# Maximum banks in new groups, and the maximum's rows turned on VectorE and moved by DMA

## The chip, the cores and the metric

The kernel runs on one core of a Trainium2 chip. The metric is the device time of the whole program in microseconds.

## The reference

Two layers, each with a gated cross-attention and a gated mixture of experts, work on 1024 query rows of 128 channels and a context of 6404 rows:

```python
x = x + jnp.tanh(g_xattn[l]) * xattn_l(layernorm(x), ctx)     # 16 heads of 8 channels
x = x + jnp.tanh(g_ffn[l]) * ffn_l(layernorm(x))              # 8 experts, 2 picked for each row
```

For each head the attention computes `softmax(q @ k.T * 8**-0.5) @ v` over all 6404 keys. Nearly all the time goes there: 2 layers x 16 heads x 1024 x 6404 scores.

## The kernel before

**Half-heads.** The work of a layer's attention is cut into 32 half-heads (a head and 512 of the 1024 queries). For each the kernel makes two passes over the keys. The maximum pass computes scores with queries on the partitions: 52 items, each 128 queries by 494 keys, go by TensorE (`max_item`, L1215) into a ring of four banks, and VectorE reduces a bank, or two neighbouring banks at once, to one or two columns of `m_part` (`max_group`, L900). When all 52 are there, `whole_max` (L908) makes the negative maximum of each query row. The score pass computes the scores again with keys on the partitions: 51 tiles of 128 keys by 512 queries (`score`, L1185, ring of three banks), whose matmul already adds the negative maximum by extra contraction rows; ScalarE takes the exponential (L718), and TensorE weighs the values with it (`weigh`, L1225).

**How the maximum reaches the scores.** The query ring `q_ring` holds rows of split queries and, from row KR = 32 on, rows that meet ones in the key ring. GpSimd (`cut_maxima`, L577) cuts the maximum into three bf16 parts, in five dependent steps. TensorE (`turn_rows`, L1170) turns them by four small matmuls with an identity, into a bank of the score ring, and ScalarE (`set_rows`, L708) copies three rows into `q_ring`. That happens behind burst 15 of the half-head before (ROWS_AT = 16).

**Order of work.** TensorE's order is written out by hand. A half-head has 17 bursts of three scores; in each burst a maximum item of a later half-head stands ahead of each score, and three weighings follow. One burst of a half-head has a fourth maximum item (FULL_BURST). `burst_items` gives the items: half-head n carries those of n + 1 from AHEAD on, and the first AHEAD of n + 2. Items of half-head 0 and the first of half-head 1 come in a first stage ahead of it, two to a burst. `item_groups` says which neighbouring banks VectorE takes together: before, in the first stage two, then in each burst first a single and then a pair, where the ring's end allows one. An item may be written when the group that holds its bank's former content is reduced.

**SP's queue.** SP issues all loads in one fixed order, with waits between. `setup` (L319) fetches the small constants and layer 0's expert weights (two requests of 2 MB, L329 and L330). `load_heads` (L446) works through the half-heads: in odd half-heads up to 27 the keys of the head after next in four groups of four DMAs (`load_keys`, L383), each group when the scores are past those keys; then the queries of half-head n + 3 (L392), then the results of the half-head before out of `o_raw` (L291, L295), and in layer 0 a piece of the mask (L352).

Of the kernel before, what the change touches and what calls it, by code (L numbers as in the profile page):

```python
# [26 lines left out]
P = 128  # L27
# [36 lines left out]
WARM = 5  # L64

# [6 lines left out]
AHEAD = 12  # L72
# [3 lines left out]
FULL_BURST = 8  # L76
ROWS_AT = 16
MPARTS = 3
# [50 lines left out]
def score_bursts(n):  # L129

    steps = [[("score", n, BURST * b + i) for i in range(BURST)] for b in range(NB)]
    if n + 1 < VH:
        steps[ROWS_AT - 1].append(("rows", n + 1, 0))
    return steps


SCORES = [("rows", 0, 0)] + [u for n in range(VH) for step in score_bursts(n) for u in step]
# [10 lines left out]
def block_kernel(nc, a, out):  # L148
    with ExitStack() as ctx:
# [61 lines left out]
        m_left = sb("m_left", [P, 2, NPAIR])  # L211
        m_cut = sb("m_cut", [P, NPAIR, MPARTS], BF16)
        ident_b = sb("ident_b", [P, P], BF16)
# [45 lines left out]
        ROW_IN, SMALL_IN = 2 * 16, 16 * 11  # L259
# [54 lines left out]
        def _(sp):  # L314
# [130 lines left out]

            def load_heads(l):  # L446

                for n in range(VH - 1):
                    if n % 2 and n // 2 + KRING < H:
                        for g, (_, c1) in enumerate(K_GROUPS):  # L450
                            sp.wait_ge(sem(f"scored{l}"), SCORE_AT["score", n, min(4 * c1, NT) - 1] + 1)
                            load_keys(l, n // 2 + KRING, g)
                    if n + QRING < VH:
                        sp.wait_ge(sem(f"scored{l}"), SCORE_AT["score", n, NT - 1] + 1)
                        load_queries(l, n + QRING)
                    move_out(l, n)
                    if l == 0 and n % 2 and n // 2 <= NFULL // MCH:
                        check_mask(n // 2)
# [4 lines left out]
            setup()  # L463
            load_heads(0)
# [10 lines left out]
                         a["w2_1"].rearrange("e (t f) d -> f (e t) d", f=P)).then_inc(sem("experts_in1"), 16)  # L475
            load_heads(1)
# [9 lines left out]
        def _(pool):  # L486
# [51 lines left out]
            def more_constants():  # L538
                link(nc.gpsimd.memset(ones_f[:, :], 1.0))
                for g in range(QG):  # L540
                    of = ident_f[32 * g:32 * g + H, 32 * g:32 * g + H].rearrange("p (h o) -> p h o", o=1).broadcast_to([H, H, HD])
                    link(nc.gpsimd.tensor_scalar(pick_h[32 * g:32 * g + H, :].rearrange("p (h d) -> p h d", d=HD), of, 1.0, 0.0, ALU.mult, ALU.add))
                for e in range(E):
                    link(nc.gpsimd.memset(rank[:, e:e + 1], float(E - e)))
                link(nc.gpsimd.tensor_tensor(pick_e[:, :], ident_f[0:2 * E, 0:E], ident_f[0:2 * E, E:2 * E], ALU.add))
                nc.gpsimd.tensor_scalar(ident_b[:, :], ident_f[:, :], 1.0, 0.0, ALU.mult, ALU.add).then_inc(sem("constants"), 1)
                pool.wait_ge(sem("constants"), 1)
# [29 lines left out]
            def cut_maxima(l, n):  # L577

                pool.wait_ge(sem("m_whole"), l * VH + n + 1)
                if n:  # L580
                    pool.wait_ge(sem(f"scored{l}"), SCORE_AT["rows", n - 1, 0] + 1)
                of, left = m_neg[:, n % 2, :], m_left[:, :, :]
                link(nc.gpsimd.tensor_scalar(m_cut[:, :, 0], of, 1.0, 0.0, ALU.mult, ALU.add))  # L583
                link(nc.gpsimd.tensor_tensor(left[:, 0, :], of, m_cut[:, :, 0], ALU.subtract))
                link(nc.gpsimd.tensor_scalar(m_cut[:, :, 1], left[:, 0, :], 1.0, 0.0, ALU.mult, ALU.add))
                link(nc.gpsimd.tensor_tensor(left[:, 1, :], left[:, 0, :], m_cut[:, :, 1], ALU.subtract))
                nc.gpsimd.tensor_scalar(m_cut[:, :, 2], left[:, 1, :], 1.0, 0.0, ALU.mult, ALU.add).then_inc(sem("m_parts"), 1)
                pool.wait_ge(sem("m_parts"), l * VH + n + 1)
# [44 lines left out]
            pool.wait_ge(sem("scored0"), SCORE_AT["score", VH - 1, NT - 1] + 1)  # L633
            nc.gpsimd.memset(q_ring[KR:KR + 32, 0:2 * HALF].bitcast(F32), 0.0).then_inc(sem("row_cleared"), 1)
            pool.wait_ge(sem("row_cleared"), 1)
# [7 lines left out]
        def _(act):  # L643
# [59 lines left out]
            def set_rows(l, unit):  # L703

                _, n, _ = unit
                off = n % QRING * HALF
                act.wait_ge(sem(f"scored{l}"), SCORE_AT[unit] + 1)
                A(q_ring[KR:ROWS_EXP, off:off + HALF], ps[KR:ROWS_EXP, e_bank(unit), :], ACT.Identity  # L708
                  ).then_inc(sem(f"exp_done{l}"), 1)

# [9 lines left out]
            def exp_all(l):  # L720

                set_rows(l, ("rows", 0, 0))
                act.wait_ge(sem(f"q_stored{l}"), 2 * 16)
                for n in range(VH):
                    for b, step in enumerate(score_bursts(n)):
                        for unit in step:
                            if unit[0] == "rows":
                                set_rows(l, unit)
                            else:
                                exp_unit(l, unit)  # L730
# [98 lines left out]
        def _(dve):  # L829
# [73 lines left out]
            def whole_max(l, n):  # L903

                dve.wait_ge(sem(f"mx_done{l}"), GROUP_OF[ITEM_AT[n, NM - 1]] + 1)
                if n > 1:
                    dve.wait_ge(sem("m_parts"), l * VH + n - 1)
                V.tensor_reduce(m_neg[:, n % 2, :], m_part[:, n % 2, :].rearrange("p (c q) -> p q c", q=NPAIR), AX.X, ALU.max, negate=True  # L908
                                ).then_inc(sem("m_whole"), 1)

            def maxima(l):
                dve.wait_ge(sem("constants"), 1)
                for g, (i, m) in enumerate(GROUPS):
# [178 lines left out]
        def _(pe):  # L1092
# [69 lines left out]
            def turn_rows(l, n):  # L1162

                unit = ("rows", n, 0)
                if SCORE_AT[unit] >= EB:
                    pe.wait_ge(sem(f"exp_done{l}"), SCORE_AT[unit] - EB + 1)
                pe.wait_ge(sem("m_parts"), l * VH + n + 1)
                pe.wait_ge(sem("constants"), 1)
                for p in range(NPAIR):
                    mm = pe.matmul(ps[KR:KR + MPARTS, e_bank(unit), P * p:P * p + P], m_cut[:, p, :], ident_b[:, :], start=True, stop=True)  # L1170
                mm.then_inc(sem(f"scored{l}"), 1)

            def score(l, unit, masked):
# [7 lines left out]
                if t == 0:  # L1181
                    pe.wait_ge(sem(f"exp_done{l}"), SCORE_AT["rows", n, 0] + 1)
# [5 lines left out]
            def max_item(l, item, masked, side=1):  # L1188
# [12 lines left out]
                if l and side == 0 and i == 0:  # L1201
                    pe.wait_ge(sem("row_cleared"), 1)
# [44 lines left out]
            def attention(l, masked):  # L1247
                for i, pair in enumerate(BURSTS[:len(FIRST_ITEMS) // 2]):
# [14 lines left out]
                    if i == NM // 2 + 2:  # L1263
# [4 lines left out]
                        turn_rows(l, 0)  # L1268
                for n in range(VH):
                    for b, items in enumerate(burst_items(n)):  # L1270
# [16 lines left out]
                        if b == ROWS_AT - 1 and n + 1 < VH:  # L1287
                            turn_rows(l, n + 1)
# [191 lines left out]
```

## Time and profile before

| what | value |
|---|---|
| median of 3 runs | 2469.12 us (2462.61 to 2488.66) |
| the profiled execution's own time | 2462.14 us |
| its span from the first to the last instruction | 2460.3 us |
| TensorE, VectorE, ScalarE busy | 97%, 86%, 77% of the span |
| mean granted TensorE clock | 0.975 |

The busy shares are means over stages: the two attention stages lie at about 93 to 1113 us and 1329 to 2334 us of the span; between and behind them stand the experts. Matmuls are pipelined and their ends are modelled, so TensorE's share is an upper one. Of each instruction the profile has a start and a duration, and instructions of one engine can overlap.

### The profile page before, as it was taken

How to read it: one execution, taken by the hardware profiler on the slowest of the kernel's cores; microseconds unless marked ns; L12 is line 12 of the kernel's file. 1: busy time of each engine (PE TensorE's matmuls, PEld its weight loads, DVE VectorE, ACT ScalarE, POOL GpSimd, SP SyncE). 2: the span in 40 equal slices, each digit the busy share in tenths (PEclk: the TensorE clock that was granted, in tenths of full speed). 3: DMA queues.
4: the chain of work that ended last, by engine and by line, in shares of the span. 5: the costliest groups of instructions: out<-in, count | busy, mean ns of one | idle time of the engine just before them, and what ended most of it. 6: DMA issues, size and time to landing. Idle time of an engine off the chain costs nothing.

```text
span 2460.3 us, 80478 instructions
## 1 busy us (share of the span) xinstructions
PE 2386.2 (97%) x34129; PEld 1382.7 (56%) x34129; DVE 2117.0 (86%) x2861; ACT 1887.5 (77%) x3594; POOL 150.9 (6%) x409
## 2 busy tenths in 40 slices
PE   8899999999999999987988999999999999999989
PEld 3556566655565655544444655655555565555543
DVE  4799999999999999954347999999999999999354
ACT  4588888888888888854333888888888888888822
POOL 4200000000000000001000000000000000000000
PEclk9999999999999999998996999999999999999989
DMA  4311111111110000021001000000000000000000
GB/s 179 116 45 45 45 45 45 45 45 45 45 45 34 34 34 34 5 110 43 12 22 55 34 34 34 34 34 33 33 33 33 33 33 33 33 33 13 3 1 9
DMA packets 43042, 99.49 MB, mean 40 GB/s; under 512 B 7060, under 2 KB 19640, under 8 KB 42424
## 3 DMA queue, kind: packets, MB, share of 16 engines
q1 hardware_dynamic: 41192, 93.97, 10.6%
q8 instruction: 270, 4.42, 0.8%
q14 instruction: 92, 0.75, 0.1%
q10 hardware_dynamic: 1488, 0.34, 0.1%
HBM read 77.11 MB, written 15.74 MB: 38 GB/s over the span
## 4 chain that ended last, share of the span: by engine, by line
PE 54%; DVE 42%; DMA 1%; POOL 1%; issue 1%; ACT 0%; SPq 0%; ACTq 0%; DVEq 0%; POOLq 0%
DVE m_part L900 41%; PE ps L1215 20%; PE ps L1225 17%; PE ps L1348 4%; PE ps L1185 4%; PE ps L1356 4%; PE ps L1139 1%; PE ps L1106 1%; PE ps L1170 1%; PE ps L1368 1%; PE ps L1238 1%; DMA w_att<-in_wq 0%; DMA k_parts<-k_ring 0%; PE ps L1324 0%; PE ps L1148 0%
## 5 line engine op out<-in xcount | busy, mean ns | idle before, releaser
L900 DVE TENSOR_REDUCE m_part<-ps 128x1 f32<-128x494 f32 (+1 forms) x2464 | 1954.1, 846 | 92.7 <-PE ps L1215 69.5
L718 ACT ACTIVATE probs<-ps 128x512 f32<-128x512 f32 (+1 forms) x3264 | 1711.1, 597 | 274.4 <-PE ps L1185 253.2
L1185 PE MATMUL ps<-q_ring,k_ring 35*128 35x512 f32 x3264 | 1190.1, 453 | 0.5 <-ACT probs L718 0.4
L1215 PE MATMUL ps<-k_ring,q_ring 33*128 33x494 f32 x3328 | 1160.7, 447 | 18.6 <-DVE m_part L900 12.6
L1225 PE MATMUL ps<-probs,v_all 128*9 128x128 f32 x26112 | 919.0, 274 | 0.0
L1215 PEld LDWEIGHTS ps<-k_ring,q_ring 33*128 33x128 f32 x3328 | 522.0, 186 | 511.3 <-DVE m_part L900 288.9
L1225 PEld LDWEIGHTS ps<-probs,v_all 128*9 128x9 f32 x26112 | 605.2, 90 | 294.9 <-issue 248.5
L1185 PEld LDWEIGHTS ps<-q_ring,k_ring 35*128 35x128 f32 x3264 | 524.6, 184 | 40.4 <-ACT q_ring L708 22.8
L583 POOL TENSOR_SCALAR m_cut<-m_neg 128x4 bf16<-128x4 f32 x64 | 12.9, 202 | 1874.0 <-DVE m_neg L908 1873.9
L771 ACT ACTIVATE probs<-ps,b_col 128x512 f32<-128x512 f32 x32 | 20.3, 684 | 66.9 <-PE ps L1348 66.9
L1020 DVE TENSOR_TENSOR probs<-big,ps 128x512 f32<-128x512 f32 x40 | 25.0, 682 | 43.1 <-ACT probs L759 25.0
L1033 DVE SCALAR_TENSOR_TENSOR probs<-ps,b_col,probs 128x512 f32<-128x512 f32 x32 | 23.9, 747 | 42.3 <-PE ps L1348 42.3
L1348 PE MATMUL ps<-big,ctx_t 128*128 128x512 f32 x128 | 60.2, 615 | 0.0
L1356 PE MATMUL ps<-probs,big 128*128 128x512 f32 x128 | 59.2, 605 | 0.6 <-DVE probs L1020 0.6
L1348 PE MATMUL ps<-big 128*128 128x512 f32 x128 | 59.2, 609 | 0.0
L759 ACT ACTIVATE big<-ps,b_col 128x512 f32<-128x512 f32 x40 | 27.4, 687 | 40.0 <-PE ps L1348 38.5
L925 DVE RECIPROCAL den_t<-den_t 128x256 f32<-128x256 f32 x2 | 3.5, 1753 | 56.9 <-DMA o_t<-o_raw 56.9
L708 ACT ACTIVATE q_ring<-ps 3x512 fp32r<-3x512 f32 x64 | 37.7, 589 | 16.5 <-PE ps L1170 15.0
L675 ACT ACTIVATE v_all<-ps 128x512 f32<-128x512 f32 (+1 forms) x26 | 15.2, 583 | 44.5 <-PE ps L1139 44.5
L1348 PEld LDWEIGHTS ps<-big,ctx_t 128*128 128x128 f32 x128 | 25.1, 198 | 31.5 <-issue 31.5
L1348 PEld LDWEIGHTS ps<-big 128*128 128x128 f32 x128 | 25.0, 197 | 31.2 <-issue 31.2
L1020 DVE TENSOR_TENSOR probs<-probs,ps 128x512 f32<-128x512 f32 x24 | 15.1, 682 | 28.5 <-ACT big L759 28.5
(147 smaller groups left out, 691.7 us busy)
## 6 DMA issues: line engine op xcount, KB each, us to landing
k_ring<-k_parts SPq DMA_DIRECT2D x372, 96.0 KB
k_ring<-k_parts SPq DMA_DIRECT2D x124, 112.2 KB
q_ring<-q_parts SPq DMA_DIRECT2D x240, 32.0 KB
big<-in_mask_t SPq DMA_DIRECT2D x10, 640.0 KB, 8.2
k_parts<-k_ring SPq DMA_DIRECT2D x12, 512.0 KB, 3.6
k_parts<-big SPq DMA_DIRECT2D x12, 512.0 KB, 3.2
o_t<-o_raw SPq DMA_DIRECT2D x254, 4.0 KB
big<-in_w SPq DMA_DIRECT2D x1, 2048.0 KB, 10.0
```

The costliest lines, as they stand in the source:

```text
L708: A(q_ring[KR:ROWS_EXP, off:off + HALF], ps[KR:ROWS_EXP, e_bank(unit), :], ACT.Identity).then_inc(sem(f"exp_done{l}"), 1)
L718: A(kept(n, t)[0:k, :], ps[0:k, e_bank(unit), :], ACT.Exp, scale=SCALE).then_inc(sem(f"exp_done{l}"), 1)
L759: A(h0_ring[u % H0], ps[:, u % 4, :], ACT.Gelu_apprx_tanh, bias=b1_col[:, 0, e * 4 + t:e * 4 + t + 1]).then_inc(sem("act_done0"), 1)
L900: V.tensor_reduce(m_part[:, n % 2, j:j + m], ps[:, i % MB:i % MB + m, 0:MW], AX.X, ALU.max).then_inc(sem(f"mx_done{l}"), 1)
L1020: V.tensor_tensor(hg_ring[:, u % 8, :], h0_ring[u % H0], ps[:, 6 + half, :], ALU.mult).then_inc(sem("gated0"), 1)
L1106: pe.matmul(ps[:, bank + c % 2, 0:w], w_att[:, l, 1, :], ctx_t[:, HALF * c:HALF * c + w], start=True, stop=True).then_inc(sem(f"k_proj{l}" ...
L1139: mm = pe.matmul(ps[0:width(t), v_bank(l, c), P * (t % 4):P * (t % 4) + P], ctx_t[:, P * t:P * t + width(t)], w_att[:, l, 2, :], start=Tru ...
L1185: pe.matmul(bank, k_ring[0:ROWS_EXP, koff:koff + P], q_ring[0:ROWS_EXP, qoff:qoff + HALF], start=not masked, stop=True).then_inc(sem(f"sco ...
L1215: pe.matmul(bank, q_ring[row:row + ROWS_MAX, qoff:qoff + P], k_ring[row:row + ROWS_MAX, koff:koff + MW], start=not masked, stop=True).then ...
L1225: mm = pe.matmul(ps[32 * g:32 * g + VW, 7, 0:QGW], v_all[:, t, h, :], kept(n, t)[:, QGW * g:QGW * g + QGW], start=(t == 0), stop=(t == NT ...
L1348: pe.matmul(ps[:, t, :], w1[:, e, P * t:P * t + P], x_t[:, HALF * half:HALF * half + HALF], start=True, stop=True).then_inc(sem(f"hidden{l ...
L1356: mm = pe.matmul(ps[:, 4 + half, :], w2[:, e, t, :], hg_ring[:, n % 8, :], start=(e == 0 and t == 0), stop=False)
```

## The change

The groups of banks change: the first stage takes singles only; behind it a burst begins with a pair where its first bank stands at ring place 0 or 2, and all others are singles. AHEAD goes from 12 to 15 and the burst with four items from 8 to 2. The way of the maximum into `q_ring` is new. GpSimd makes two float32r parts, high and low, in two steps (`m_hl`). VectorE transposes the 128x32 square in 32x32 blocks into `m_rows`, two groups after the whole maximum. SP moves the first eight partitions of each block (two parts by four query tiles) by four DMAs into the two rows KR + 1 and KR + 2 of `q_ring`. The first score of a half-head waits for these DMAs. `turn_rows`, `set_rows`, ROWS_AT, the identity in bf16 and the clearing of row KR between the layers go.

```diff
-AHEAD = 12
+AHEAD = 15
-FULL_BURST = 8
-ROWS_AT = 16
-MPARTS = 3
+FULL_BURST = 2
+ROWS_GROUP = 3
+TURN_AFTER = 2
+SQUARE = 32
...
-        first = k >= len(FIRST_ITEMS) // 2
+        pair = k >= -(-len(FIRST_ITEMS) // 2) and i % MB in PAIR_AT
         while left:
-            two = left > 1 and not first and i % MB != MB - 1 and ITEMS[i][0] == ITEMS[i + 1][0]
+            two = left > 1 and pair
             out.append((i, 2 if two else 1))
-            i, left, first = i + out[-1][1], left - out[-1][1], False
+            i, left, pair = i + out[-1][1], left - out[-1][1], False
...
+            def move_maxima(l, n):
+
+                sp.wait_ge(sem("m_turned"), l * VH + n + 1)
+                off = n % QRING * HALF
+                rows = q_ring[KR + 1:KR + 1 + PARTS, off:off + HALF].rearrange("a (p x) -> a p x", p=NPAIR)
+                for b in range(P // SQUARE):
+                    sp.dma_start(rows[:, :, SQUARE * b:SQUARE * b + SQUARE].bitcast(F32),
+                                 m_rows[SQUARE * b:SQUARE * b + PARTS * NPAIR, n % 2, :]).then_inc(sem("rows_in"), 16)
...
                 for n in range(VH - 1):
-                    if n % 2 and n // 2 + KRING < H:
-                        for g, (_, c1) in enumerate(K_GROUPS):
+                    keys_left = n % 2 and n // 2 + KRING < H
+                    for g, (_, c1) in enumerate(K_GROUPS):
+                        if g == ROWS_GROUP:
+                            move_maxima(l, n + 1)
+                        if keys_left:
...
             setup()
+            move_maxima(0, 0)
             load_heads(0)
...
+            move_maxima(1, 0)
             load_heads(1)
...
+                of, high, low = m_neg[:, n % 2, :], m_hl[:, n % 2, 0:NPAIR], m_hl[:, n % 2, NPAIR:2 * NPAIR]
+                link(nc.gpsimd.tensor_scalar(high, of, 1.0, 0.0, ALU.mult, ALU.add))
+                nc.gpsimd.tensor_tensor(low, of, high.bitcast(F32), ALU.subtract).then_inc(sem("m_low"), 1)
...
+            def turn_maxima(l, n):
+
+                dve.wait_ge(sem("m_low"), l * VH + n + 1)
+                if l * VH + n > 1:
+                    dve.wait_ge(sem("rows_in"), MAX_IN * (l * VH + n - 1))
+                V.transpose(m_rows[:, n % 2, :], m_hl[:, n % 2, :].bitcast(F32)).then_inc(sem("m_turned"), 1)
...
                         whole_max(l, n)
+                        turn_at[min(g + TURN_AFTER, len(GROUPS) - 1)] = n
+                    if g in turn_at:
+                        turn_maxima(l, turn_at[g])
...
                 if t == 0:
-                    pe.wait_ge(sem(f"exp_done{l}"), SCORE_AT["rows", n, 0] + 1)
+                    pe.wait_ge(sem("rows_in"), MAX_IN * (l * VH + n + 1))
```

## Rows read from the trace of the kernel before

**Rows 1.** Page: busy us, share of the span, instructions, by engine.
```profile
PE 2386.2 (97%) x34129; PEld 1382.7 (56%) x34129; DVE 2117.0 (86%) x2861; ACT 1887.5 (77%) x3594; POOL 150.9 (6%) x409
```

**Rows 2.** VectorE in order of time: start us, us, instructions that follow each other.
```profile
617.65 1.18 DVE L900 TENSOR_REDUCE m_part<-ps 128x2 f32<-128x988 f32 x1
618.86 0.25 DVE L908 TENSOR_REDUCE m_neg<-m_part 128x4 f32<-128x52 f32 x1
619.02 1.76 DVE L900 TENSOR_REDUCE m_part<-ps 128x1 f32<-128x494 f32 x2
619.60 1.75 DVE L900 TENSOR_REDUCE m_part<-ps 128x2 f32<-128x988 f32 x2
...
650.16 0.24 DVE L908 TENSOR_REDUCE m_neg<-m_part 128x4 f32<-128x52 f32 x1
```

**Rows 3.** Groups by form, whole span: count, busy us, mean ns of one, idle before.
```profile
L900 DVE TENSOR_REDUCE m_part<-ps 128x2 f32<-128x988 f32 x864 | 1017.7, 1181 | 53.5 <-PE ps L1215 41.4 <-POOL ident_b L546 11.6
L900 DVE TENSOR_REDUCE m_part<-ps 128x1 f32<-128x494 f32 x1600 | 1009.0, 666 | 39.2 <-PE ps L1215 28.1
...
L708 ACT ACTIVATE q_ring<-ps 3x512 fp32r<-3x512 f32 x64 | 37.7, 589 | 16.5 <-PE ps L1170 15.0
```

**Rows 4.** The chain that ended last, 580 to 595 us: start us, us, what.
```profile
585.29 0.42 PE ps L1215
...
586.98 0.42 PE ps L1215
...
592.55 0.21 PE ps L1170 x4
```

**Rows 5.** TensorE in order of time: first scores of half-heads 0 and 17.
```profile
92.55 0.50 PE L1185 MATMUL ps<-q_ring,k_ring 35*128 35x512 f32 x1
...
594.79 0.49 PE L1185 MATMUL ps<-q_ring,k_ring 35*128 35x512 f32 x1
```

**Rows 6.** GpSimd in order of time, behind the whole maximum at 618.86.
```profile
619.53 0.20 POOL L584 TENSOR_TENSOR m_left<-m_neg,m_cut 128x4 f32<-128x4 f32 x1
```

**Rows 7.** SP's requests in order of time: start us, us to issue, count.
```profile
99.92 0.83 SPq L330 DMA_DIRECT2D big<-in_w  x1
...
565.88 2.69 SPq L291 DMA_DIRECT2D o_t<-o_raw  x4
...
570.03 26.55 SPq L383 DMA_DIRECT2D k_ring<-k_parts  x16
```

**Rows 8.** The chain that ended last, at the end of layer 1's attention.
```profile
2336.17 1.99 DMA o_t<-o_raw
```

**Rows 9.** Windows: length, busy by engine, PEclk, DMA share of sixteen engines, GB/s.
```profile
572.60:580.00 7.40, 7.40 (x123) 4.33 (x121) 7.39 (x11) 6.37 (x13) 0.00 (x0) 1.00 0.14 55
580.00:588.00 8.00, 7.92 (x127) 4.61 (x125) 7.95 (x12) 6.77 (x13) 0.12 (x1) 1.00 0.14 52
588.00:595.00 7.00, 6.99 (x122) 4.38 (x122) 6.83 (x9) 6.28 (x13) 0.88 (x5) 1.00 0.13 52
```

**Rows 10.** DMA requests by line: count, KB of one, median us from issue to landing.
```profile
big<-in_w SPq DMA_DIRECT2D x1, 2048.0 KB, 10.0
...
b_col<-in_bk SPq DMA_DIRECT2D x1, 0.5 KB, 2.2
b_col<-in_bq SPq DMA_DIRECT2D x1, 0.5 KB, 6.3
...
big<-in_w SPq DMA_DIRECT2D x1, 0.5 KB, 16.6
```

**Rows 11.** Windows at two gaps of TensorE and what follows: columns as in rows 9.
```profile
30.20:32.00 1.80, 0.34 (x3) 0.03 (x2) 1.27 (x2) 1.36 (x3) 1.63 (x3) 1.00 0.12 47
32.00:36.00 4.00, 4.00 (x19) 2.11 (x19) 3.20 (x3) 1.44 (x3) 1.31 (x2) 1.00 0.49 177
43.70:45.60 1.90, 0.18 (x3) 0.10 (x1) 1.19 (x1) 1.90 (x4) 0.68 (x1) 0.99 0.11 40
45.60:52.40 6.80, 6.61 (x17) 3.27 (x16) 1.19 (x1) 3.17 (x6) 6.60 (x4) 0.50 0.21 80
```

More of the change, by code:

```diff
@@ L64 @@
 WARM = 5
+PAIR_AT = 0, 2
 LEAD = 3
@@ L129, in score_bursts @@
 def score_bursts(n):
[L131 to L137, printed above, removed]
+    return [[("score", n, BURST * b + i) for i in range(BURST)] for b in range(NB)]
+SCORES = [u for n in range(VH) for step in score_bursts(n) for u in step]
 SCORE_AT = {u: n for n, u in enumerate(SCORES)}
@@ L210, in block_kernel @@
         m_neg = sb("m_neg", [P, 2, NPAIR])
-        m_left = sb("m_left", [P, 2, NPAIR])
-        m_cut = sb("m_cut", [P, NPAIR, MPARTS], BF16)
-        ident_b = sb("ident_b", [P, P], BF16)
+        m_hl = sb("m_hl", [P, 2, SQUARE], F32R)
+        m_rows = sb("m_rows", [P, 2, SQUARE])
         w_att = sb("w_att", [P, 2, 4, C])
@@ L258, in block_kernel @@
         CTX_CHUNKS = [(0, 2 * HALF), (2 * HALF, 6 * HALF), (6 * HALF, TK)]
-        ROW_IN, SMALL_IN = 2 * 16, 16 * 11
+        ROW_IN, SMALL_IN, MAX_IN = 2 * 16, 16 * 11, (P // SQUARE) * 16
         K_IN, Q_IN, OUT_IN = 4 * 16, 4 * 16, (QG + 2) * 16
@@ L579, in cut_maxima @@
                 pool.wait_ge(sem("m_whole"), l * VH + n + 1)
[L580 to L588, printed above, removed]
+                if l * VH + n > 1:
+                    pool.wait_ge(sem("m_turned"), l * VH + n - 1)
+                of, high, low = m_neg[:, n % 2, :], m_hl[:, n % 2, 0:NPAIR], m_hl[:, n % 2, NPAIR:2 * NPAIR]
+                link(nc.gpsimd.tensor_scalar(high, of, 1.0, 0.0, ALU.mult, ALU.add))
+                nc.gpsimd.tensor_tensor(low, of, high.bitcast(F32), ALU.subtract).then_inc(sem("m_low"), 1)
+                pool.wait_ge(sem("m_low"), l * VH + n + 1)
             def add_out_bias(l):
@@ L720, in exp_all @@
             def exp_all(l):
-                set_rows(l, ("rows", 0, 0))
                 act.wait_ge(sem(f"q_stored{l}"), 2 * 16)
@@ L726, in exp_all @@
                         for unit in step:
[L727 to L730, printed above, removed]
+                            exp_unit(l, unit)
                         if n and b == 0:
@@ L1160, in queries @@
                               start=True, stop=True).then_inc(sem(f"q_proj{l}"), 1)
[L1162 to L1171, printed above, removed]
             def score(l, unit, masked):
@@ L1200, in max_item @@
                     pe.wait_ge(*query_in(l, n))
-                if l and side == 0 and i == 0:
-                    pe.wait_ge(sem("row_cleared"), 1)
                 if half == 0 and (l or h):
@@ L1247, in attention @@
             def attention(l, masked):
-                for i, pair in enumerate(BURSTS[:len(FIRST_ITEMS) // 2]):
+                for i, pair in enumerate(BURSTS[:-(-len(FIRST_ITEMS) // 2)]):
                     c, late = i // 2, i % 2
@@ L1286, in attention @@
                                 weigh(l, n - 1, BURST * (NB - 1) + i)
-                        if b == ROWS_AT - 1 and n + 1 < VH:
-                            turn_rows(l, n + 1)
                         if n == 0 and 0 < b < 6:
```

18 lines of the change are left out of this document (5 added, 13 removed).

## The prediction

> **What bounds the kernel now.** I read the page's busy lines first, then single instructions on VectorE and the groups by form, then TensorE's chain, SP's requests and the DMA windows, last the clock. VectorE is busy for 2117 of 2460 us [rows 1], so the stage decides. Inside attention one half-head (17 score bursts, 52 maximum items) repeats every 31.30 us, the distance of two whole-maximum reductions [rows 2]. Is that VectorE's own work? A reduction of one bank lasts 666 ns, of two 1181 ns [rows 3], but they overlap: a single and the pair behind it are over in 1.76, so the pair began 0.58 after the single; the pair and the single behind it take 1.75, so the pair holds the engine 1.75 - 0.66 = 1.09 [rows 2]. 1600 singles and 864 pairs ran [rows 3]; 64 pairs belong to the two first stages, so 26 singles and 13 pairs make a half-head: 26 x 0.58 + 13 x 1.09 = 29.25, and 0.16 for the whole maximum [rows 2]. Of 31.30 some 1.9 us are lost waiting for banks. TensorE is close behind: an unstalled burst goes from 585.29 to 586.98 [rows 4], 1.69 us, and 17 of them with a fourth item (0.33, from the steps of such a burst) make 29.1.
>
> **The grouping.** Before, a burst's third item may be written only when the whole pair of the burst before it is reduced, and one single (0.58) covers the bank's way back through TensorE, where the matmul alone lasts 0.49 [rows 5]. After, a pair stands first, and at ring places 0 and 2 only; every bank comes back with at least two singles' worth (1.16) still to reduce. So I expect VectorE not to wait inside a half-head. The price is fewer pairs: counted from the new lists, 245 pairs and 1107 singles in the 1597 items behind the first stage, 8 pairs and 36 singles for 52: 8 x 1.09 + 36 x 0.58 = 29.6. Add the whole maximum's 0.16 and its wait for the last reduction, 0.12 (1.21 from the pair at 617.65 to the whole maximum, against 1.09 [rows 2]).
>
> **The transpose** is new on VectorE and no row has one. From below it is the whole maximum's 0.16, a reduction of more elements in a row; from above twice that reduction's full 0.25 [rows 2], a drain and a refill, so 0.5. I take 0.2, nearer the small one, as the rows are short. Its wait for POOL is hidden: POOL's second step ends 0.87 after the whole maximum began [rows 6], and VectorE has two groups (1.16) to do first; without that cover it would cost about 0.7. **A half-head that nothing else holds up takes 29.6 + 0.16 + 0.12 + 0.2 = 30.1 us**, 1.2 less than now (0.9 to 1.25 with the bounds of the transpose).
>
> **What goes at no price:** the four turning matmuls (0.21 us [rows 4]), ScalarE's 64 copies of 589 ns [rows 3] and three of POOL's five steps. VectorE's reductions hide them all; had TensorE been the bound, 0.2 a half-head would be the gain. POOL's clearing of the ring's row lay beside the stage between. AHEAD 15 brings the whole maximum one burst earlier, and moves three items from the last half-head into two more bursts of the first stage; in layer 1 I cost that at 0, between 3 less and 4 more.
>
> **The rows' way.** Four DMAs for each of 64 half-heads go onto SP's queue, 0.67 each to issue (2.69 for four of this size [rows 7]), and their landing now releases the half-head's first score. Alone a small DMA lands 1.99 after its issue [rows 8]. The half-head of the rows stretches from 563.49 (594.79 [rows 5] less 31.30) and its whole maximum is at 618.86 - 31.30 = 587.56, 24.1 after the start. One burst earlier and turned 1.5 later is still about 24; 2.7 of issue and 2.0 of landing make 28.7 of 30.1: in time, where nothing else is in the queue.
>
> In odd half-heads 1 to 27 of each layer (28 in all) SP also fetches the next head's keys. The first request is at 570.03 [rows 7], 6.5 after the start. The keys then keep a share of 0.13 to 0.14 of the DMA engines busy, two of sixteen, at 52 to 55 GB/s without a break [rows 9]. The first three groups, twelve requests of 96 KB (1.18 MB), need 7.4 x 55 + 8 x 52 + 7 x 52 KB from 572.6, which is until 595. So group 2 lands 31.5 after the half-head's start or up to 1.2 later, and the rows are issued behind it. The queue keeps its order: a 0.5 KB bias alone landed after 2.2 us, the next, issued behind a 64 KB weight, after 6.3 [rows 10]. With 0.6 for four small transfers behind the keys (0.1 to 1.0) the rows land at 32.7 (31.6 to 33.7); the next half-head wants them at 30.1. **TensorE waits 2.6 us (1.5 to 3.6)**, in order, with the burst's second and third maximum items queued behind the waiting score. VectorE has at most four banks in hand, and TensorE, at 29.1, can't make it up, so I pass the wait on whole. A keyed half-head takes 32.7, 1.4 more than now.
>
> The Trainium skill's "DMA: Bandwidth & Descriptors" (Queues, rings and completion order) says that each DMA engine takes the descriptors of SP's ring in the order of the ring. The trace agrees so far, with 6.3 against 2.2 us; by that rule the wait is the full one, and by a queue that let the rows past the keys the sum would be the first rival's.
>
> **The clock.** A stretch of 1.9 us in which TensorE had 0.18 of work was followed by 6.8 us at half clock; one of 1.8 with 0.34 was not [rows 11]. A wait of 2.6 is longer than both. A fall costs at most 6.8 / 2 less the 1.0 by which TensorE is faster than VectorE, 2.4, and at least nothing. I take 1.0 for each keyed half-head, as some waits will not bring a fall and part of the slow time lies inside the wait.
>
> **The first rows of layer 0** are issued behind the whole setup, whose last request, an expert weight of 2 MB, goes out at 99.92 [rows 7] and lands 16.6 later (its row lists it with 0.5 KB), at 116.5; the one ahead of it took 10.0 [rows 10]. The first score stands at 92.55 now [rows 5]. With 0.6 for the rows it moves to 117.1: +24.5 (23 to 26). TensorE stands still for that long and restarts at half clock: +2.5 (0 to 3.4, half of 6.8). In layer 1 the weights go out earlier and land before the score, in the cover of the first stage; without it 5 us.
>
> **The sum**, against the profiled execution's own 2462.1 (7 under the median shown, 0.5 under the lowest run): 34 free half-heads x -1.2 = -41; 28 keyed x (+1.4 + 1.0) = +67; the start +27. Together +53: **2515 us**, slower. About 1%, 25 us, is what a measurement can tell from no change.
>
> **The rivals.**
> First, faster: the rows land ahead of the keys, as such small transfers may pass them. For it: fourteen of sixteen engines carry no keys. Against it: the order of landings. Then all 62 steps gain 1.2: -74 + 27, 2415; 2388 if the first rows pass the weights too. It decides from a landing under 30.1 after the start. Chance 0.17.
> Second, the same wait with no fall of the clock: -41 + 39 + 27, 2487; with a wait of 1.9 and no slow restart 2466. For it: the gap that lowered nothing. Chance 0.30, of it 0.20 within 1%, 0.10 slower.
> Third, the grouping does not do what it says: a pair at the head waits for two banks at once, and VectorE loses as much as now. Free half-heads stay at 31.3, the rows at 32.7 hold up keyed ones by 1.4: 28 x 1.4 + 27 = +66, 2528. Against it: the cover of 1.16. Chance 0.10.
> The forecast, waits with the clock falling in part: 0.43, its own range 2500 to 2570 (at the top a wait of 3.4 and 2.0 of clock: -41 + 28 x 4.2 + 29).
>
> Faster 0.17; within 1% 0.20; slower 0.43 + 0.10 + 0.10 = 0.63. The range takes in all but the first rival: from 2455 (a wait of 1.6, no fall, the start at its lower bound) to 2570.
>
> **What would show it.** Whole maxima 30.1 apart after free half-heads and 33 to 34 after keyed ones; TensorE's first score of every second half-head released by a DMA into the query ring, 2 to 3 us late, 28 times; half clock behind some of these; the first score near 117; reductions without gaps in free half-heads. I am wrong if all distances are alike, if the first score comes before 100, or if VectorE still waits inside a free half-head.

## The result: slower by half, and the profile after

The changed kernel takes **3662.15 us**, median of 4 runs (3657.06 to 3694.36), against 2474.96 us for the kernel before in the same comparison: a ratio of **1.481, 95% interval 1.471 to 1.492**. The prediction was 2515 us, 2455 to 2570. The profiled execution took 3694.36 us, with a mean granted clock of 0.557 (0.975 before).

The page of the changed kernel: busy us by engine, the granted clock in 40 slices, and the shares of the chain that ended last.

```profile
PE 3612.9 (98%) x33893; PEld 1934.8 (52%) x33893; DVE 2169.7 (59%) x3299; ACT 1861.4 (50%) x3530; POOL 110.1 (3%) x216
...
PEclk8555555555555555557888555555555555555559
...
PE 94%; DVE 2%; SPq 1%; DMA 1%; issue 0%; ACT 0%; POOL 0%; ACTq 0%; DVEq 0%; POOLq 0%
```

VectorE's busy time has hardly moved (2117.0 in [rows 1]), TensorE's has grown by 1227 us, and TensorE is now the whole chain. The clock row says why: 5 is half speed, and it covers nearly all of both attention stages. The groups of the same page show it for each instruction (count, busy us, mean ns, idle before):

```profile
L894 DVE TENSOR_REDUCE m_part<-ps 128x1 f32<-128x494 f32 (+1 forms) x2838 | 1994.4, 755 | 1225.2 <-PE ps L1207 1211.9
...
L1179 PE MATMUL ps<-q_ring,k_ring 35*128 35x512 f32 x3264 | 1755.3, 668 | 19.4 <-DMA q_ring<-m_rows 19.0
L1207 PE MATMUL ps<-k_ring,q_ring 33*128 33x494 f32 x3328 | 1724.8, 656 | 8.6 <-DVE m_part L894 7.9
L1217 PE MATMUL ps<-probs,v_all 128*9 128x128 f32 x26112 | 1564.6, 405 | 0.0
```

A score lasts 668 ns on average (0.49 at full clock [rows 5]). TensorE's waits for the rows come to 19.0 us in the whole run; VectorE's idle time, 53.5 + 39.2 before [rows 3], is now 1225.2, nearly all for TensorE's maximum items. So the waits themselves are small, and what follows them is not. Windows over the four stretches (columns as in [rows 9]):

```profile
97.30:111.70 14.40, 0.00 (x0) 0.00 (x0) 0.00 (x0) 0.00 (x0) 0.00 (x0) 0.50 0.93 289
150.00:1680.00 1530.00, 1530.00 (x15356) 828.71 (x15345) 947.38 (x1385) 811.16 (x1562) 44.85 (x76) 0.50 0.07 24
1967.80:2039.40 71.60, 68.82 (x1126) 42.83 (x1128) 65.16 (x100) 55.70 (x106) 0.78 (x4) 1.00 0.06 23
2039.50:3590.00 1550.50, 1540.56 (x15321) 836.30 (x15314) 916.48 (x1363) 815.35 (x1567) 11.37 (x58) 0.50 0.05 18
```

Read PE busy against the length, then PEclk. In the first line TensorE stands still for the first rows of layer 0, behind the expert weights. In the second it is busy for 1530.00 of 1530.00 us and still gets 0.50, which is 1.2 GHz of 2.4. The third line is layer 1 before its first wait, at full clock. TensorE in order of time shows what ends it:

```profile
2035.38 0.48 PE L1207 MATMUL ps<-k_ring,q_ring 33*128 33x494 f32 x1
2038.12 0.47 PE L1179 MATMUL ps<-q_ring,k_ring 35*128 35x512 f32 x1 [2.25 <-DMA q_ring<-m_rows]
...
2038.97 1.06 PE L1217 MATMUL ps<-probs,v_all 128*9 128x128 f32 x24
...
2041.54 1.47 PE L1217 MATMUL ps<-probs,v_all 128*9 128x128 f32 x24
```

The score at 2038.12 is the first of layer 1's third half-head, the first one behind a half-head that fetches keys. It waits 2.25 us for the rows. The next weighings take 1.06 and then 1.47 us in place of 0.84, as the clock falls between them, and it stays down for 1553 us, to 3592.5. SP's requests explain the wait as the prediction did:

```profile
2011.90 16.42 SPq L381 DMA_DIRECT2D k_ring<-k_parts  x12
2029.45 2.61 SPq L450 DMA_DIRECT2D q_ring<-m_rows  x4
```

Twelve key requests stand ahead; the four rows, issued from 2029.45, release the score 8.7 us later. Ahead of that wait, at full clock, VectorE does in layer 1 what was expected of it:

```profile
1997.27 0.25 DVE L902 TENSOR_REDUCE m_neg<-m_part 128x4 f32<-128x52 f32 x1
1997.44 1.75 DVE L894 TENSOR_REDUCE m_part<-ps 128x2 f32<-128x988 f32 x2
1999.11 0.20 DVE L910 STREAM_TRANSPOSE m_rows<-m_hl 128x32 f32<-128x32 f32 x1
1999.24 6.31 DVE L894 TENSOR_REDUCE m_part<-ps 128x1 f32<-128x494 f32 x9
```

The next whole maximum starts at 2027.38, 30.11 later; the transpose lets the next reduction begin after 0.13. At half clock whole maxima are 50.9 apart.

**Where 1231.8 us of span come from** (3692.1 less 2460.3), by the first scores of the half-heads: the first score of layer 0 19.2 later (111.78 against 92.55 [rows 5]); layer 0 from its first half-head to its last +609.6 (1583.9 against 974.3); the stage between the layers +15.4; layer 1 +565.6 (1541.3 against 975.7); the last half-head and what follows +22.0.

### The profile page after: what moved, and what is told of

It is laid out like the page before. It is cut to its first block, busy times and chain, and to the rows that moved or that the text cites. A ratio compares the mean times of both kernels' runs of the same rounds, so it can differ in the third digit from the quotient of the medians.

```text
span 3692.1 us, 80440 instructions
## 1 busy us (share of the span) xinstructions
PE 3612.9 (98%) x33893; PEld 1934.8 (52%) x33893; DVE 2169.7 (59%) x3299; ACT 1861.4 (50%) x3530; POOL 110.1 (3%) x216
## 4 chain that ended last, share of the span: by engine, by line
PE 94%; DVE 2%; SPq 1%; DMA 1%; issue 0%; ACT 0%; POOL 0%; ACTq 0%; DVEq 0%; POOLq 0%
PE ps L1207 42%; PE ps L1217 40%; PE ps L1179 4%; PE ps L1337 3%; PE ps L1345 2%; DVE m_part L894 1%; PE ps L1144 1%; PE ps L1111 1%; SPq L450 0%; PE ps L1357 0%; PE ps L1230 0%; DMA k_parts<-k_ring 0%; DMA w_att<-in_wq 0%; DMA q_ring<-m_rows 0%; SPq L381 0%
## 5 line engine op out<-in xcount | busy, mean ns | idle before, releaser
L894 DVE TENSOR_REDUCE m_part<-ps 128x1 f32<-128x494 f32 (+1 forms) x2838 | 1994.4, 755 | 1225.2 <-PE ps L1207 1211.9
L1179 PE MATMUL ps<-q_ring,k_ring 35*128 35x512 f32 x3264 | 1755.3, 668 | 19.4 <-DMA q_ring<-m_rows 19.0
L1207 PE MATMUL ps<-k_ring,q_ring 33*128 33x494 f32 x3328 | 1724.8, 656 | 8.6 <-DVE m_part L894 7.9
L1217 PE MATMUL ps<-probs,v_all 128*9 128x128 f32 x26112 | 1564.6, 405 | 0.0
L1217 PEld LDWEIGHTS ps<-probs,v_all 128*9 128x9 f32 x26112 | 813.4, 121 | 922.2 <-ACT probs L716 637.7
L1207 PEld LDWEIGHTS ps<-k_ring,q_ring 33*128 33x128 f32 x3328 | 892.9, 308 | 563.0 <-DVE m_part L894 264.4
L1179 PEld LDWEIGHTS ps<-q_ring,k_ring 35*128 35x128 f32 x3264 | 880.2, 308 | 40.7 <-DMA q_ring<-m_rows 17.1
L595 POOL TENSOR_SCALAR m_hl<-m_neg 128x4 fp32r<-128x4 f32 x64 | 12.3, 193 | 3118.0 <-issue 2477.5
L1111 PE MATMUL ps<-ctx_t,w_att 128*128 128x512 f32 (+1 forms) x52 | 33.4, 731 | 9.8 <-DVE big L866 9.8
L707 ACT ACTIVATE o_raw<-ps 128x128 f32<-128x128 f32 x64 | 17.8, 278 | 40.2 <-PE ps L1217 40.2
```

What stands on the lines that cost most here:

```text
L894: V.tensor_reduce(m_part[:, n % 2, j:j + m], ps[:, i % MB:i % MB + m, 0:MW], AX.X, ALU.max).then_inc(sem(f"mx_done{l}"), 1)
L1111: pe.matmul(ps[:, bank + c % 2, 0:w], w_att[:, l, 1, :], ctx_t[:, HALF * c:HALF * c + w], start=True, stop=True).then_inc(sem(f"k_proj{l}" ...
L1179: pe.matmul(bank, k_ring[0:ROWS_EXP, koff:koff + P], q_ring[0:ROWS_EXP, qoff:qoff + HALF], start=not masked, stop=True).then_inc(sem(f"sco ...
L1207: pe.matmul(bank, q_ring[row:row + ROWS_MAX, qoff:qoff + P], k_ring[row:row + ROWS_MAX, koff:koff + MW], start=not masked, stop=True).then ...
L1217: mm = pe.matmul(ps[32 * g:32 * g + VW, 7, 0:QGW], v_all[:, t, h, :], kept(n, t)[:, QGW * g:QGW * g + QGW], start=(t == 0), stop=(t == NT ...
```

## The experiments

**One wait in the kernel before.** Nothing of the change is in this kernel; TensorE is held once, in burst 3 of half-head 11, for moves of the results that are under way anyway.

```diff
+                        if l == 0 and n == 11 and b == 3:
+                            pe.wait_ge(sem("o_moved"), OUT_IN * 11)
                         for i in range(max(BURST, len(items))):
```

> The kernel before, with one more wait on TensorE: ahead of burst 3 of half-head 11 of layer 0 it waits for the DMAs that carry away the results of half-head 10, which land some 8 us after that half-head began, so TensorE stands for about 2.4 us, once. Nothing else is changed. Theory: that one wait brings the clock down and it does not come back until the maxima of layer 0 end: 20 half-heads x 19.6 = +390, about 2860 us. Rival, as I had predicted: half clock for about 7 us and back, 2465 to 2470 us.

Measured: **2883.82 us** (before 2463.79). The instruction that waited, and the windows before and behind it:

```profile
464.17 0.78 PE L1215 MATMUL ps<-k_ring,q_ring 33*128 33x494 f32 x1 [2.11 <-DMA den_t<-o_raw]
```

```profile
464.20:1477.90 1013.70, 1013.70 (x10143) 553.56 (x10144) 635.54 (x788) 544.38 (x1043) 38.09 (x109) 0.50 0.07 22
109.20:464.10 354.90, 351.79 (x5824) 211.63 (x5822) 344.56 (x448) 306.33 (x592) 25.62 (x60) 1.00 0.16 52
```

One stand-still of 2.11 us, and the clock is at half for the 1014 us that are left of layer 0; half-heads go from 31.3 to 51.3 us. Layer 1, without a wait, runs at full clock. So one wait, with nothing of the change, brings the loss that each layer of the changed kernel shows.

**A shorter wait at the same place.** The same wait, placed behind the scores of that burst, ahead of its weighing.

```diff
+                        if l == 0 and n == 11 and b == 3:
+                            pe.wait_ge(sem("o_moved"), OUT_IN * 11)
                         if n == 0 and b == 0:
                             for _ in range(6):
                                 keep_warm()
```

> The kernel before with the same one wait as in the run of 2883.8 us, in burst 3 of half-head 11 of layer 0, but placed behind that burst's scores and maximum items and ahead of its weighing, so that TensorE stands still for about 0.9 us instead of 2.1. Theory (only a wait near 2 us and over lowers the clock): 2465. Rival (any wait beyond the usual 0.4 us does): 2860 to 2885, as with the longer wait.

Measured: 2471.45 us (before 2468.33). TensorE in order of time, then the window behind it:

```profile
446.83 0.84 PE L1225 MATMUL ps<-probs,v_all 128*9 128x128 f32 x24 [1.22 <-DMA den_t<-o_raw]
```

```profile
447.00:520.00 73.00, 72.79 (x1210) 43.75 (x1203) 70.71 (x92) 62.78 (x122) 4.93 (x11) 1.00 0.13 44
```

A wait of 1.22 us costs its 1.2 us (that half-head takes 32.5 in place of 31.3) and nothing more, as the second rival counts a wait without a fall.

**Both waits for rows taken away, as I thought.** ROWS_GROUP 2 puts the rows ahead of the keys' group 2; the first rows go ahead of the groups 1 to 3 of head 1, and so ahead of the weights.

```diff
-ROWS_GROUP = 3
+ROWS_GROUP = 2
...
                         load_keys(0, 1, g)
+                move_maxima(0, 0)
...
             setup()
-            move_maxima(0, 0)
```

> The changed kernel, but the rows' DMAs are issued ahead of the keys' third group (ROWS_GROUP 2), and the first rows of layer 0 ahead of the last three groups of the first keys and of the whole setup, so neither waits behind another load. Theory: it is the two waits of TensorE that bring the clock down, and a fallen clock does not come back by itself inside attention. Without the waits the clock stays up, every half-head takes 30.1 us, 62 x -1.2 = -74 and 3 later at the start: about 2390 us. Rival: the new stream (singles, no turning matmuls) can't hold the full clock even without a wait: it falls somewhere in each layer, 50.9 us a half-head behind that, 2700 to 3650 us. Second rival: the groups are no better than before: 2460.

Measured: **3030.75 us**, ratio 1.232 (1.228 to 1.236). Layer 1 came out as hoped, 30.1 from its second half-head on (its first took 34.0); layer 0 did not. Its windows, SP's requests, and the score that waited:

```profile
128.80:1651.10 1522.30, 1521.47 (x15236) 823.27 (x15237) 939.01 (x1371) 805.84 (x1551) 44.48 (x74) 0.50 0.07 24
1937.90:2900.40 962.50, 957.27 (x16295) 612.20 (x16291) 920.27 (x1409) 861.28 (x1659) 12.14 (x62) 1.00 0.09 31
```

```profile
113.40 0.84 SPq L328 DMA_DIRECT2D big<-in_w  x1
120.47 6.27 SPq L451 DMA_DIRECT2D q_ring<-m_rows  x4
```

```profile
129.63 0.76 PE L1179 MATMUL ps<-q_ring,k_ring 35*128 35x512 f32 x1 [2.74 <-DMA q_ring<-m_rows]
```

The first rows were free of the weights; the **second** half-head's rows now stood behind them. One wait of 2.74 us was left, and it cost layer 0 its clock for 1522 us. The edit had not taken away the cause, only moved it by a half-head.

**The rows earlier, the start as it is.** ROWS_GROUP 2 alone, first once, then in several runs.

```diff
-ROWS_GROUP = 3
+ROWS_GROUP = 2
```

> The changed kernel with ROWS_GROUP 2 alone: rows ahead of the keys' third group; layer 0's first rows still behind the expert weights. Theory: layer 0 is at half clock from its first score on (the standstill at 98 to 111 us), 50.9 a half-head; layer 1 has no wait any more, keeps its clock and takes 30.1: 3660 less 29 x 20.8, about 3055 us. Rival (the keys' wait is not what brought layer 1 down): layer 1 falls as well, about 3650.

Measured: **2443.59 us**, far from what I expected. I had taken it from the profile of the changed kernel that the wait at layer 0's start costs that layer its clock. Here the same wait came (14.9 us), and the clock came back behind it:

```profile
124.00:144.40 20.40, 6.74 (x73) 3.79 (x73) 3.02 (x4) 3.15 (x6) 0.00 (x0) 0.50 0.63 200
144.50:1086.40 941.90, 935.47 (x15854) 597.77 (x15852) 925.35 (x1417) 836.56 (x1612) 45.09 (x76) 1.00 0.12 39
```

> The kernel of the single look with 2443.6 us (rows ahead of the keys' group 2, first rows still behind the expert weights) once more, several times. There the clock came back 6.8 us after the 14.9 us wait at the start of layer 0; in the changed kernel, after the same wait and with the same instructions behind it, it did not. Theory A (whether it comes back there is not set by the kernel): runs of about 2415 to 2445 and of about 3050 beside each other. Theory B (something of the earlier rows brings it back each time): all runs between 2410 and 2450.

Measured: 2432.93 us (2427.32 to 2435.5, 4 runs), ratio 0.985 (0.981 to 0.989). No run fell in five, so theory A found nothing for it in this kernel. With the keyed waits gone the change is 1.5% faster, the late start included; the half-heads take 30.1 in both layers, all but the first and the last two of each.

**The changed kernel once more.** The same kernel, for a second profile.

> The changed kernel itself once more, for a second profile. In the first one layer 0 was at half clock from the wait for its first rows on, so it cannot show which wait costs layer 0 its clock. The other runs of this kernel were 31 to 37 us shorter, which is about what two half-heads cost at half clock (2 x 20.8 less the slow bursts until the clock is back). Theory: near 3660; the clock comes back after the first rows' wait, as it did with the rows requested earlier, and falls for good at the third half-head's first score, the first behind a half-head that fetches keys, after a wait of about 2.3 us, as in layer 1. Rival (the wait for the first rows costs layer 0 its clock): 3690, half clock from about 97 on.

Measured: 3642.15 us. Its windows:

```profile
114.70:128.60 13.90, 0.00 (x0) 0.00 (x0) 0.00 (x0) 0.00 (x0) 0.00 (x0) 0.50 0.95 298
135.20:195.20 60.00, 57.91 (x1015) 37.55 (x1011) 57.70 (x88) 50.68 (x97) 0.79 (x4) 1.00 0.07 25
196.60:1664.00 1467.40, 1467.40 (x14715) 793.26 (x14703) 906.06 (x1324) 778.09 (x1498) 44.06 (x72) 0.50 0.07 24
...
2012.50:2350.30 337.80, 337.80 (x3392) 182.86 (x3393) 209.32 (x306) 179.78 (x347) 2.35 (x12) 0.50 0.06 20
2350.40:2391.30 40.90, 39.46 (x678) 25.22 (x670) 39.91 (x62) 34.99 (x68) 0.78 (x4) 1.00 0.10 36
```

```profile
195.37 0.47 PE L1179 MATMUL ps<-q_ring,k_ring 35*128 35x512 f32 x1 [2.13 <-DMA q_ring<-m_rows]
```

The clock was back at 135 and fell for good behind the third half-head's wait of 2.13 us, as in layer 1. So two profiles of one kernel lose layer 0 at different waits: in the first at the start already, here at the first keyed half-head. The other runs of this kernel, 31 to 37 us under the first, fit the second pattern; of these only the times are on record. The last two lines hold something else: in layer 1 the clock once came back with nothing added, after 338 us, and the next keyed wait (2.85 us, at 2392.78) took it away again.

**More work for TensorE at half clock.** The kernel of 3030.75 us, with eight keep-warm groups in each of bursts 1 to 8 of half-head 6. Such a group is four small matmuls on zeros; the kernel itself has some in the first six bursts of each layer, and nowhere else in the attention.

```diff
+                        if l == 0 and n == 6 and 0 < b < 9:
+                            for _ in range(8):
+                                keep_warm()
                         if n == 0 and 0 < b < 6:
```

> The kernel of 3030.8 us, whose clock falls at the second half-head of layer 0 and stays down for 1522 us, with eight more keep-warm groups (32 small matmuls on zeros) in each of bursts 1 to 8 of half-head 6 of layer 0, some 18 us of TensorE work at half clock; nothing of the result changes. Theory (the half clock holds itself: the attention's stream alone does not bring it back, more TensorE work does, and a clock that is back stays): half-heads 7 to 31 take 30.1 instead of 50.9, 3031 + 18 - 25 x 20.8 = 2529. Rival (the clock is held down through the attention whatever TensorE does): 3050.

Measured: **2538.65 us**. TensorE in order of time:

```profile
408.87 1.47 PE L1217 MATMUL ps<-probs,v_all 128*9 128x128 f32 x24
410.12 1.74 PE L1236 MATMUL ps<-neg_i,zeros 128*9 128x256 bf16 x32
...
412.89 0.84 PE L1217 MATMUL ps<-probs,v_all 128*9 128x128 f32 x24
```

Behind the first of the eight added sets a weighing takes 0.84 again, not 1.47; the clock stays at full for the 764 us to the end of layer 0. So the half clock is not imposed by the stage: the attention's own stream left it where it was for 263 us, and it rose 1.4 us after the first added set began. One run alone does not rule out a rise by chance; the next has more sets.

**The same in the changed kernel.** Its waits stay; the eight groups stand in burst 1 of every even half-head from 2 on.

```diff
+                        if n and n % 2 == 0 and b == 1:
+                            for _ in range(8):
+                                keep_warm()
                         if n == 0 and 0 < b < 6:
```

> The changed kernel, waits and all, with eight more keep-warm groups (32 small matmuls on zeros) in burst 1 of every even half-head from 2 on in both layers, that is after each of the 28 waits for rows behind keys. Theory (the wait itself is as small as its 2.3 us; what costs the time is that the clock does not come back alone): each keyed half-head costs the wait of 2.3, two bursts at half clock (2 x 1.2) and 1.7 or less for the added matmuls, so 30.1 + 6 = 36, 5 over that of before; 2466 + 28 x 5 - 34 x 1.2 + 25 = 2590, between 2540 and 2640. Rival (the clock is not to be brought back in this kernel, or falls again at once): 3600 or more.

Measured: 2968.71 us, between both. The waits of TensorE for the rows (us in all, times, longest), and windows:

```profile
PE ps L1179 <- DMA q_ring<-m_rows: 70.2, 22, 15.9
```

```profile
190.60:197.30 6.70, 6.70 (x91) 3.74 (x90) 2.92 (x4) 3.36 (x7) 0.00 (x0) 0.50 0.15 57
197.40:255.30 57.90, 56.74 (x963) 35.95 (x963) 57.41 (x88) 50.66 (x97) 3.72 (x5) 1.00 0.12 39
323.70:436.20 112.50, 111.56 (x1147) 61.22 (x1149) 66.12 (x96) 57.46 (x111) 3.68 (x5) 0.50 0.08 28
```

One wait is the start's; the other 21, 54.3 us together, are keyed ones of 2.6 us on average, and the clock fell behind each of the 21. Behind 12 of them it was back within the same half-head (the first window line: 6.8 us), behind 9 only at the set two half-heads later (the third: some 112 us). In these nine cases that next set, with no wait just ahead of it, lifted the clock nine times of nine. All 21 returns came 0.7 to 3.2 us after a set began, so they are no chance. 9 x 2 half-heads x 20.8 = 374, and with the 2590 expected 2964. That is closer than the sum deserves, as seven of the 28 waits in it, 5 us each, did not come; but the mechanism stands, and what I had wrong is that one set does it each time.

**The grouping alone.** The kernel before with the new groups, AHEAD 15 and FULL_BURST 2, and the old way of the row.

```diff
-AHEAD = 12
+AHEAD = 15
-FULL_BURST = 8
+FULL_BURST = 2
...
-        first = k >= len(FIRST_ITEMS) // 2
+        pair = k >= -(-len(FIRST_ITEMS) // 2) and i % MB in PAIR_AT
```

> The kernel before with the new groups, AHEAD and four-item burst alone; the rows still go by turning matmuls and ScalarE's copy. Theory (VectorE bound, no wait inside): 29.6 + 0.16 + 0.12 = 29.9 us a half-head, 62 x -1.4 = -87 and two longer first stages: about 2380 us, clock up throughout. Rival: the turning matmuls and the copy of 0.6 us leave a gap that VectorE feels, 0.3 to 0.6 a half-head: 2400 to 2415. Second rival: the groups alone bring nothing: 2460; or the stream without VectorE's waits loses the clock: over 2700.

Measured: 2436.03 us, ratio 0.988 (0.984 to 0.991). Half-heads take 30.55, not 29.9. A wait of one half-head says where most of the rest is:

```profile
PEld ps L1186 <- ACT q_ring L709: 0.4, 1, 0.4
```

TensorE's first score waits 0.4 us for ScalarE's copy of the turned row, once in each half-head (22.6 us over 62), and VectorE, which has no slack left for it with the new groups, loses it: it is busy for 296.74 of 300 us from 300 to 600, against 299.65 in the next run below, which has the new way. The new way takes 30.1, so turning the row on VectorE is worth 0.45 a half-head. The rest of the shortfall lies outside the half-heads: in this profile the first score came at 114.18 and the stage between the layers took 11 us longer.

**A version without waits: where do the weights go?** Three places for layer 0's two expert weights, in the kernel of 3030.75 us.

```diff
             def setup():
...
-                sp.dma_start(w1_0, a["w1_0"].rearrange("e d f -> d e f")).then_inc(sem("experts_in0"), 16)
-                sp.dma_start(w2_0.rearrange("p e t d -> p (e t) d"),
...
             load_heads(0)
+            sp.dma_start(w1_0, a["w1_0"].rearrange("e d f -> d e f")).then_inc(sem("experts_in0"), 16)
+            sp.dma_start(w2_0.rearrange("p e t d -> p (e t) d"),
...
```

> The changed kernel with both rows' waits mended: the rows of the maxima are requested ahead of the keys' group 2, the first rows ahead of the keys' groups 1 to 3 of head 1, and layer 0's two expert weights only after the attention of layer 0, so that neither the first nor the second rows stand behind them. Theory (a wait of some 2 us in the attention costs the clock for the rest of that layer; without one it stays): no fall, 62 half-heads at 30.1 instead of 31.3, 2463.8 - 62 x 1.2 = 2390, between 2380 and 2415 by how the clock stands in the first 100 us. Rival (the clock falls for another reason that comes with the change, as the fuller VectorE or the transposes): layer 0 at 50.9 us for a half-head again, 3000 or more.

Measured: **2414.81 us**, ratio 0.980 (0.976 to 0.984). No fall, and 30.1 in all half-heads of both layers but the first and the last two. The missing 20 us lie between the layers, 288 us against 262, where VectorE waits for stores that now stand behind the weights (waits: us in all, times, longest):

```profile
DVE big L878 <- DMA k_parts<-big: 26.2, 1, 26.2
```

Next, the two weights at the start of half-head 24.

```diff
                 for n in range(VH - 1):
+                    if l == 0 and n == 24:
+                        sp.dma_start(w1_0, a["w1_0"].rearrange("e d f -> d e f")).then_inc(sem("experts_in0"), 16)
+                        sp.dma_start(w2_0.rearrange("p e t d -> p (e t) d"),
...
```

> The kernel of 2414.8 us with layer 0's two expert weights requested at the start of half-head 24, which fetches neither keys nor a piece of the mask, instead of behind layer 0's last rows. There they stood ahead of the stores of layer 1's keys, and VectorE waited 26.2 us for those, once. The two weights landed 8.5 us each in an idle queue, so they are in before that half-head's rows are requested, 24 us after its start. Theory: the stage between the layers goes back to some 270 us from 288 (its 262 of before, two more bursts of first items, and the clock's variation), 2414.8 - 18 = 2397, between 2388 and 2405. Rival (the weights hold up the rows of that half-head, and the clock falls for the last seven half-heads): 2397 + 7 x 20.8 = 2540.

Measured: 2534.3 us, ratio 1.028 (1.024 to 1.032). The rival's number, to 6 us: SP's requests and the score that waited.

```profile
844.00 9.88 SPq L456 DMA_DIRECT2D big<-in_w  x1
860.79 8.00 SPq L448 DMA_DIRECT2D q_ring<-m_rows  x4
```

```profile
870.95 0.76 PE L1180 MATMUL ps<-q_ring,k_ring 35*128 35x512 f32 x1 [3.00 <-DMA q_ring<-m_rows]
```

I had taken 8.5 us for a weight from an idle queue; here keys were still in it, and the rows were held. One wait of 3.00 us cost the last seven half-heads 20.8 each. Last, the weights apart.

```diff
-                    if l == 0 and n == 24:
+                    if l == 0 and n == 29:
                         sp.dma_start(w1_0, a["w1_0"].rearrange("e d f -> d e f")).then_inc(sem("experts_in0"), 16)
+                    if l == 0 and n == 30:
                         sp.dma_start(w2_0.rearrange("p e t d -> p (e t) d"),
...
```

> The kernel of 2414.8 us with layer 0's two expert weights apart: the first requested at the start of half-head 29, the second at that of half-head 30, behind which no keys are left in the queue (in half-head 24 they stood behind keys until about 845, and its rows landed 10.0 us after their issue). The rows of half-head 31 have some 8 to 12 us to spare. Theory (no wait of 2 us in the attention, no fall, and the stores of layer 1's keys no longer behind the weights): the stage between the layers back to about 272 us from 288, 2399, between 2388 and 2410. Rival (the second weight still holds up rows or VectorE at the end of layer 0): 2415 or more; with a fall there up to 2440.

Measured: **2411.26 us** (2399.62 to 2428.44, 6 runs), ratio **0.975 (0.969 to 0.981)**. The stage between the layers went from 288 to 276, and VectorE's wait for the stores from 26.2 to 13.7, but in this profile layer 0's first score came 11 us later (108.95 against 97.56), as the first 100 us vary by the clock. I had expected 2399, 2410 at most. Of the two versions none is shown to be the better; both beat the kernel before by some 2%, and the changed kernel by a third.

## Why the prediction was wrong, step by step

**VectorE as the bound, the grouping, the transpose: right where the clock is full.** A free half-head was to take 30.1; layer 1's one free half-head took 30.11, and every one without waits 30.1. Reductions follow each other without gaps (VectorE is busy for 299.65 of 300 us in the kernel of 2414.81 us), and the third rival, that the grouping does nothing, falls with that.

**What goes at no price: wrong, with no effect on the sum.** I priced the turning matmuls and ScalarE's copies at nothing. With the new groups and the old row, half-heads take 30.55: the copy is not hidden. The changed kernel has neither, so its 30.1 came out.

**The rows' way: right for each wait, wrong in their number.** 2.6 us (1.5 to 3.6) were said for the wait behind the keys; 2.25 and 2.13 came at the first ones, and 2.6 is the average over the 21 (2.03 to 3.04). The queue kept its order: behind twelve key requests the rows landed 8.5 us after their issue, 0.14 ahead of the score, and ahead of group 2 they landed 3.6 after it. By the Trainium skill's "DMA: Bandwidth & Descriptors" (Queues, rings and completion order) each DMA engine takes the descriptors of a ring in the ring's order; the trace agrees. But the count, 28 waits, was wrong: at half clock a half-head lasts 50.9 us, the rows are 5 to 8 us early, and no wait comes while the clock is down. The changed kernel's first profile has two waits in all.

**The first rows of layer 0: the way right, the numbers outside their bounds.** A first score at 117.1 was said, 24.5 later than before (23 to 26) after a standstill as long; 111.78 and 128.70 were seen, 19.2 and 36.2 later, behind waits of 16.75 and 15.35. Both came 15.9 us after the issue of the second weight, near the 17.2 that the sum had (16.6 + 0.6); but that request went out at 95.92 and 112.82, not at 99.92. The 2.5 for a restart at half clock is of the right size where the clock came back, 6.4 us behind the wait's end in the second profile: that half-head took 33.9, against 31.1 in the kernel of 2414.81 us, which has no such wait. In the first it did not come back in that layer, and there this term failed as the next one did.

**The clock: the step that failed.** "A fall costs at most 6.8 / 2 less the 1.0 by which TensorE is faster than VectorE, 2.4, and at least nothing. I take 1.0 for each keyed half-head". The condition was right, as a wait over 2 us did lower the clock. The price was not: it was 20.8 us for every half-head up to the end of the layer (50.9 less 30.1), some 600 us for one fall. I took the length of the slow time, 6.8 us, from the stage ahead of the attention [rows 11], and carried it to a stage with another stream of work. What should have been asked is what, in the attention, brings the clock back. In the kernel before, the keep-warm groups stand in the first six bursts of a layer and in no other half-head; that was in the code, and I did not use it. The Trainium skill's "TensorE: Matmul & The Clock Gate" (HAM oscillation — how this bites in real kernels) describes a loop in which each wait for a DMA lowers the clock and the transition is paid once per wait. That is what my term priced. The runs differ: paid once, and then for up to 1553 us of unbroken work, and the measurement decides.

So the sum had the right sign and the wrong size by a factor of 23: +53 said, against 1232 between the two profiled executions (3694.36 less 2462.14). The second rival, the wait without a fall, was seen only at 1.22 us, in the kernel before. The first rival's condition, rows ahead of the keys, was made by ROWS_GROUP 2: 2432.93 against the 2415 that it named.

**What stays open.** Why the clock came back behind the start's wait in seven executions (the five runs with the rows earlier, three of them by their time alone, the second profile of the changed kernel, and that with the added sets), but not in the first profile of the changed kernel, whose instructions behind that wait are the same; why one added set right behind a wait lifted it in only 12 cases of 21; and why it once came back with nothing added. What in the attention's stream keeps a fallen clock down is open too. No run here tells these apart.

## What to carry to other kernels

A wait on a tuned TensorE stream is to be priced with what follows it: look whether the stage has, by itself, ever brought a fallen clock back, and if the trace shows no such case, put the rest of the stage at half clock into the range. When a transfer becomes the releaser of TensorE, list every request that can stand ahead of it in its queue, the one-time ones (weights) and those of the neighbouring iterations included, since one wait left over costs as much as all of them. A few matmuls on zeros at the place where a wait can't be avoided are a cheap second line, if not a sure one: one set right behind the wait did it in 12 cases of 21, a second one later in the other nine.

## What the runs showed of the hardware

- Behind the first half-head of a layer, every wait that stood TensorE still for 2.0 us or more (2.03 to 3.04, and one of 4.94) came with a fall to 1.2 GHz within 2 us of its end, 29 of 29 over seven traces; the one wait of 1.22 us did not. No wait between 1.22 and 2.03 us was seen there.
- A fallen clock stayed down although the records have TensorE busy all the time: 1553, 1522, 1468, 1123 and 1014 us, each to the end of its layer or nearly so; a sixth stretch, of 1591 us, begins with the start's wait in the changed kernel's first profile. Once in these traces it came back with nothing added, after 338 us. One such wait was enough to lose the clock.
- At half clock the half-head is bound by TensorE at 50.9 us (51.3 in the kernel before), 1.69 times the 30.1 of full clock and not twice: TensorE's own work does not double (24 weighings take 1.47 us in place of 0.84, 1.75 times), and at full clock VectorE is the bound.
- The same code has its first score at 92.55 in one execution of the kernel before, at 93.75 in the run with the short wait and at 111.15 in that with the long one, both of which differ from it only later. The last of these was at half clock from 58 to 109 us.
